# A graph network on one core: VectorE's comparisons placed between the max and sum pairs of a chunk, and b0 added from PSUM

### Which function is being tuned?

```python
h = jnp.maximum(_layernorm(x), 0.0)
feat = jnp.concatenate([h[dst], h[src] - h[dst]], axis=-1)
msg = feat @ W.T + b                                   # b is b0 in the kernel
agg = jax.ops.segment_max(msg, dst, num_segments=6250) # non-finite -> 0
x = x + relu(agg)
h = jnp.maximum(_layernorm(x), 0.0)
agg = jax.ops.segment_sum(edge_attr, dst, num_segments=6250)
m = jnp.concatenate([h, agg, u[batch]], axis=1)
m = relu(m @ W1 + b1)
m = relu(m @ W2 + b2)
x = x + m @ W3 + b3
```

### Which lines change?

The comparisons of a chunk no longer stand ahead of its waits. After each pair `beside` puts one piece: half of the low bits after pairs 0 and 2, the high bits after pair 4, and one of the node-name comparisons after pairs 1, 3, 5 and 6, where the pass has them. The gathers of a chunk are awaited together as before. The counting semaphores become one for all slots. TensorE spreads b0 over the partitions into PSUM (one more matmul), and the addition to A reads it there instead of from SBUF.

```diff
             pe.wait_ge(diag_ready, 1)
-            pe.matmul(pT[:, 1, 0:P], ones[:], diag[:], start=True, stop=True).then_inc(thr_ready, 1)
+            pe.matmul(pT[:, 1, 0:P], ones[:], diag[:], start=True, stop=True)
+            pe.matmul(pT[:, 1, P:2 * P], ones[0:1, :], b0_rows[0:1, :], start=True, stop=True).then_inc(thr_ready, 1)
...
             def histogram(i, s):
-                pe.wait_ge(onehots[s], i * 2 + 2)
+                pe.wait_ge(onehots, i * (SLOTS * 3) + s * 3 + 3)
...
-                mm.then_inc(counted[s], 1)
+                mm.then_inc(counted, 1)
...
-            dve.tensor_tensor(A, A, b0_rows[:].rearrange("p (a d) -> p a d", a=1).to_broadcast([P, NT, D]),
+            dve.tensor_tensor(A, A, pT[:, 1, P:2 * P].rearrange("p (a d) -> p a d", a=1).to_broadcast([P, NT, D]),
                               ALU.add).then_inc(dve_own, 1)
...
+            def low_bits(i, s, h):
+
+                n = CHUNK // 2
+                k0 = i * (SLOTS * CHUNK) + s * CHUNK + h * n
+                dve.tensor_tensor(
+                    oh_lo[:, s, h * n:(h + 1) * n], iota_f.rearrange("p (a q) -> p a q", a=1).to_broadcast([P, n, P]),
+                    lo_b[:, bass.ds(k0, n)].rearrange("p (k a) -> p k a", a=1).to_broadcast([P, n, P]),
+                    ALU.is_equal).then_inc(onehots, 1)
...
+            def beside(i, s, q, j):
+
+                if j == 0 and later(i):
+                    dve.wait_ge(counted, i * SLOTS + s - (SLOTS - 1))
+                if j in (0, 2):
+                    low_bits(i, s, j // 2)
+                elif j == 4:
+                    high_bits(i, s)
+                elif j < CHUNK - 1 and since(i, FIRST - 1) and not (isinstance(i, int) and i == LOOPS - 1):
+                    if s == 0 and j == 1:
+                        dve.wait_ge(names_taken, i - FIRST + 2)
+                    lo, hi = DVE_SPLIT[s]
+                    m = lo + (j // 2 if j < CHUNK - 2 else 3)
+                    if m < hi:
+                        one_hot(i + 1, 1 - q, m)
 
             def chunk(i, s, q, last=False):
                 k0 = i * (SLOTS * CHUNK) + s * CHUNK
                 on_pe = since(i, FIRST) and s >= SLOTS - ON_PE
 
-                if later(i):
-                    dve.wait_ge(counted[s], i)
-                dve.tensor_tensor(
-                    oh_lo[:, s], iota_f.rearrange("p (a q) -> p a q", a=1).to_broadcast([P, CHUNK, P]),
-                    lo_b[:, bass.ds(k0, CHUNK)].rearrange("p (k a) -> p k a", a=1).to_broadcast([P, CHUNK, P]),
-                    ALU.is_equal).then_inc(onehots[s], 1)
-                dve.tensor_tensor(
-                    oh_hi[:, s], iota_f[:, 0:NT].rearrange("p (a q) -> p a q", a=1).to_broadcast([P, CHUNK, NT]),
-                    hi_b[:, bass.ds(k0, CHUNK)].rearrange("p (k a) -> p k a", a=1).to_broadcast([P, CHUNK, NT]),
-                    ALU.is_equal).then_inc(onehots[s], 1)
-                if since(i, FIRST - 1) and not (isinstance(i, int) and i == LOOPS - 1):
-                    if s == 0:
-                        dve.wait_ge(names_taken, i - FIRST + 2)
-                    one_hots(i + 1, 1 - q, *DVE_SPLIT[s])
                 if not last:
                     dve.wait_ge(gathered[s], i * (16 * (CHUNK - 1)) + 16 * (CHUNK - 1) + 16 * FIRST if on_pe
                                 else i * (16 * CHUNK) + 16 * CHUNK)
...
                     else:
                         ins.then_inc(sum_done[s], 1)
+                    beside(i, s, q, j)
```

More of the change, by code:

```diff
@@ L220, in gnn_block @@
         const_set = sem("const_set")
-        pool_own = sem("pool_own")
         w0_ready = sem("w0_ready")
@@ L241, in gnn_block @@
         init_set = sem("init_set")
-        last_gathered = [sem(f"last_gathered{j}") for j in range(CHUNK)]
         none_set = sem("none_set")
@@ L245, in gnn_block @@
         gathered = [sem(f"gathered{s}") for s in range(SLOTS)]
+        last_gathered = [sem(f"last_gathered{j}") for j in range(CHUNK)]
         attr_in = [sem(f"attr_in{s}") for s in range(SLOTS)]
@@ L251, in gnn_block @@
         sum_done = [sem(f"sum_done{s}") for s in range(SLOTS)]
-        onehots = [sem(f"onehots{s}") for s in range(SLOTS)]
-        counted = [sem(f"counted{s}") for s in range(SLOTS)]
+        onehots = sem("onehots")
+        counted = sem("counted")
         hist_done = sem("hist_done")
@@ L1043, in _, with one_hot @@
                 split3(g)
-            def one_hots(i, q, lo, hi):
+            def one_hot(i, q, m):
                 used = NT // PERIOD * BY_DVE - 1
[L1048 to L1057, removed]
+                p, k = divmod(m, BY_DVE)
+                t = p * PERIOD + BY_ACT + k
+                if m < 2 * BY_DVE - 1:
+                    if since(i, FIRST + 1):
+                        dve.wait_ge(oh_dve_used, (i - FIRST) * used + m - 2 * BY_DVE + 2)
+                else:
+                    dve.wait_ge(oh_dve_used, (i - FIRST) * used + max(m - 2 * BY_DVE + 1, 1))
+                dve.tensor_scalar(oh_dve_at(q * (used + 1) + m), names[q], node_col[:, t:t + 1],
+                                  None, ALU.is_equal).then_inc(oh_dve_ready, 1)
@@ new lines, in oh_dve_at @@
+            def oh_dve_at(n):
+                return oh_dve[n % (2 * BY_DVE)]
+            def low_bits(i, s, h):
[5 more added lines that the diff above has]
+                    ALU.is_equal).then_inc(onehots, 1)
@@ new lines, in high_bits @@
+            def high_bits(i, s):
+                k0 = i * (SLOTS * CHUNK) + s * CHUNK
+                dve.tensor_tensor(
+                    oh_hi[:, s], iota_f[:, 0:NT].rearrange("p (a q) -> p a q", a=1).to_broadcast([P, CHUNK, NT]),
+                    hi_b[:, bass.ds(k0, CHUNK)].rearrange("p (k a) -> p k a", a=1).to_broadcast([P, CHUNK, NT]),
+                    ALU.is_equal).then_inc(onehots, 1)
+            def beside(i, s, q, j):
[12 more added lines that the diff above has]
+                        one_hot(i + 1, 1 - q, m)
```

### What did one profiled run look like?

One profiled execution on the slowest core, in us unless ns is written; L12 is line 12 of the kernel. 1 busy time (PEld: TensorE's weight loads), 2 busy tenths in 40 slices (PEclk: granted clock), 3 DMA queues, 4 the chain that ended last, 5 costly groups with the idle time before them and its releaser, 6 DMA issues.

```text
span 1141.0 us, 19522 instructions
## 1 busy us (share of the span) xinstructions
PE 805.6 (71%) x5036; PEld 457.3 (40%) x5036; DVE 895.6 (78%) x2574; ACT 857.8 (75%) x1274; POOL 839.4 (74%) x835
## 2 busy tenths in 40 slices
PE   6513676777778787787887778868778687831487
PEld 6401343444344444444444444434444343410255
DVE  7597768688788798887987879969789698766475
ACT  4562777779879798988997988978979799800375
POOL 4588777777777777777777777777777777775772
PEclk9956889889889899988998999989989899975699
DMA  7628667767778688777876787868778687674353
GB/s 194 186 62 233 182 187 213 212 185 221 221 215 245 194 242 237 206 218 211 254 230 195 227 238 217 238 181 238 230 206 244 187 255 224 201 217 144 93 150 102
DMA packets 80149, 232.00 MB, mean 203 GB/s; under 512 B 19318, under 2 KB 39286, under 8 KB 66871
## 3 DMA queue, kind: packets, MB, share of 16 engines
q1 hardware_dynamic: 53143, 174.44, 48.5%
q0 software_dynamic: 26768, 56.54, 21.7%
q10 hardware_dynamic: 144, 0.13, 0.1%
HBM read 115.40 MB, written 115.65 MB: 202 GB/s over the span
## 4 chain that ended last, share of the span: by engine, by line
POOL 65%; issue 23%; DVE 4%; DMA 4%; PE 3%; SPq 1%; DVEq 0%; ACT 0%; POOLq 0%; ACTq 0%
POOL ring L500 62%; POOL ring L529 3%; DMA ring<-B_rows,src_t 2%; DVE ring L1099 1%; DVE ring L1111 1%; SPq L390 1%; PE pM L790 1%; DVE stats L919 0%; DVE edges L1056 0%; PE pO L873 0%; DMA X<-x_dram 0%; PE pM L851 0%; PE pH L861 0%; PE pM L852 0%; DMA ring<-run_rows,end_i 0%
## 5 line engine op out<-in xcount | busy, mean ns | idle before, releaser
L500 POOL DMA_INDIRECT ring<-B_rows,src_t x760 | 774.9, 1020 | 242.9 <-issue 228.3
L790 PE MATMUL pM<-edges,AB 128*128 128x384 bf16 x2352 | 613.1, 345 | 0.0
L790 PE MATMUL pM<-edges,tiles 128*128 128x384 bf16 x1176 | 408.0, 347 | 220.3 <-DVE edges L1056 179.7
L609 ACT ACTIVATE edges<-w_both,tiles 128x384 bf16<-128x384 f32 x840 | 441.3, 601 | 99.7 <-PE pM L790 97.4
L1099 DVE SCALAR_TENSOR_TENSOR ring<-ring,drop 128x128 f32<-128x128 f32 x760 | 261.6, 344 | 121.9 <-DMA ring<-B_rows,src_t 121.9
L612 ACT ACTIVATE edges<-edges,ones 128x1920 bf16<-128x1920 bf16 x168 | 318.4, 1895 | 5.5
L790 PEld LDWEIGHTS pM<-edges,AB 128*128 128x128 bf16 x2352 | 241.3, 103 | 154.8 <-issue 36.3
L1111 DVE SCALAR_TENSOR_TENSOR ring<-ring,keep 128x128 f32<-128x128 f32 x832 | 286.6, 344 | 4.4 <-issue 4.4
L790 PEld LDWEIGHTS pM<-edges,tiles 128*128 128x128 bf16 x1176 | 120.2, 102 | 363.6 <-DVE edges L1056 222.4
L1056 DVE TENSOR_SCALAR edges<-pT,tiles 128x384 bf16<-128x384 f32 x336 | 185.4, 607 | 25.5 <-issue 24.7
L1065 DVE TENSOR_TENSOR oh_lo<-pO,lo_b 128x1024 bf16<-128x1024 f32 x104 | 126.6, 1217 | 32.0 <-issue 27.5
(11 more groups left out here) (142 smaller groups left out, 383.9 us busy)
## 6 DMA issues: line engine op xcount, KB each, us to landing
run_rows<-ring SPq DMA_DIRECT2D x103, 1024.0 KB, 5.1
ring<-edge_attr_dram SPq DMA_DIRECT2D x104, 448.0 KB
ring<-B_rows,src_t POOLq DMA_INDIRECT x760, 3.3
ring<-edge_attr_dram SPq DMA_DIRECT2D x104, 60.0 KB
X<-x_dram SPq DMA_DIRECT2D x6, 448.0 KB, 6.8
B_rows<-AB SPq DMA_DIRECT2D x7, 256.0 KB, 2.7
out_dram<-ring SPq DMA_DIRECT2D x7, 256.0 KB, 2.8
B_rows<-AB SPq DMA_DIRECT2D x7, 192.0 KB, 2.7
```

The costliest lines, as they stand in the source:

```text
L500: pool.indirect_dma_start(gat[:, s, j, :], None, B_rows, bass.IndirectOffsetOnAxis(ap=src_t[:, k0 + j:k0 + j + 1], axis=0)).then_inc(signa ...
L609: ins = act.activation(oh_act[r][:, k, :], names_sb, ACT.Abs, bias=node_neg[:, t:t + 1])
L790: mm = pe.matmul(pGT[q], B_parts[part][:, t, :], hot, start=(t == 0 and part == 0), stop=(t == NT - 1 and part == 2))
```

### What were the times without the change?

| what | value |
|---|---|
| time, median of 3 | 1141.75 us (1138.39 to 1145.14) |
| profiled execution | 1142.76 us, span 1141.0 us |
| busy: PE, DVE, ACT, POOL | 805.6, 895.6, 857.8, 839.4 us |
| chain that ended last, by engine | POOL 65%, issue 23%, DVE 4%, DMA 4%, PE 3% |
| the same, by line | POOL gathers of L500 62% |
| DVE L1099 (max) waits for gathers | 121.9 us, 35 times |
| POOL L500 waits for DVE L1099 | 3.0 us, 10 times |

### What did the forecast say?

The prediction took GpSimd's 760 gathers to bound the kernel from about 38 to 1043 us. Savings of 5.9 + 18 - 5 = 19 us gave 1123 us, range 1106 to 1142.

### What happened to the run time?

New time over old: 0.9852, so faster.

The kernel after takes 1125.61 us (median of 4 runs, 1123.53 to 1127.43) against 1143.22 us of the kernel before beside it: ratio 0.9852, 95% interval 0.9814 to 0.9890. It is 17.6 us faster; 1123 us was forecast, in a range from 1106 to 1142.

A forecast was written before the change was run, and what follows sets the result against it.

The forecast's parts named there:

- GpSimd bounds: From about 38 to 1043 us GpSimd's 760 gathers set the time, hardly ever waiting for VectorE; the change moves no gather.
- The addition: Addition of b0: read from PSUM, the gather beside it falls from 6.82 to 0.94 us, 5.9 us off the path.
- The six unrolled passes: Their 24 chunks: pieces break runs of 4.3 us into ones of 0.5 to 1.6 us, 18 us saved.
- what would be left of the pairs' delays: In the six unrolled passes' 24 chunks, 13 of about 31 us of gather delay were expected to remain.
- the preparation ahead of the pairs: Preparation other than the b0 addition: an estimated 6 us of gather delay, set apart from the chunks' 31 us.
- The looped passes: Pairs are now spread over nearly the whole chunk, so more gathers meet them: 5 us added.
- The rival: Looped passes: every gather meets a pair, loses 0.06 us more, 38 us over some 640; about 1156 us; slower given 0.12.
- the sum of 19 us: Whole kernel: 5.9 us for the addition plus 18 for the unrolled passes minus 5 for the looped ones, saved.

### Why was the prediction right, and what was off?

**The cause.** GpSimd's 760 gathers set the time, and VectorE's runs of max and sum pairs (instructions of 0.34 us, started 0.26 us apart) held them, as did its addition of b0 from SBUF. The change put comparisons that read PSUM between the pairs and b0 into PSUM, and the gathers' busy time fell by 20.2 us (774.9 to 754.7), while the span fell by 19.2. With extra copies from PSUM put between the pairs of the six unrolled passes, and nothing moved or left out, the kernel before fell from 1141.73 to 1122.04 us. The reading that the moved comparisons themselves give the gain would have made that kernel no faster. Whether such a break works because it reads PSUM or by the wait that comes with it isn't shown.

**GpSimd bounds, and takes the gain in full.** Right. The 0.30 us of issue between gathers stayed, and VectorE's longer work behind a chunk's last gather hardly made GpSimd wait: 4.9 us in all, 1.3 us at most, against 3.0 before.

**The addition, forecast at 5.9 us.** Right in size. The instruction took 6.68 us in both kernels, with a gather of 6.82 us beside it when b0 was in SBUF and gathers of 0.94 us when it was in PSUM. In the kernel before, that part alone took 5.5 us off the gathers (774.9 to 769.4 us) and 4.6 us off the time (ratio 0.9960, 0.9946 to 0.9975): the early passes shifted, and some of the freed time was lost to the runs of the next pass. The Trainium skill, page SBUF — State Buffer, section Who interferes with whom, states that a VectorE instruction with two SBUF inputs contends with a GpSimd instruction that reads SBUF, and that one with at most one SBUF input, outside its two-port modes, doesn't. With the gather's offsets read from SBUF, the trace agrees: 6.82 us against 0.94.

**The six unrolled passes, forecast at 18 us beside the addition.** Under-sized: with the addition they gained 29.5 us (13.2 in the first pass, 8.7 in the next three, 7.6 in the last two), so about 23.6 us beside it. The mis-sized term is what would be left of the pairs' delays: 13 of 31 us by the forecast, 9.0 of 33.5 us measured; the preparation ahead of the pairs, put at 6 us both before and after, cost 3.8 us before and 4.6 after. The forecast had the pieces cut runs of 4.3 us into ones of 0.5 to 1.6 us. It overlooked that a chunk's last three pairs are followed by the next chunk's first one, 2.2 us in all; this cost nothing, since a gather there went free at the seam, 0.82 us after the third of the pairs, and took 1.75 us instead of up to 4.25.

**The looped passes, forecast to lose 5 us.** Right in direction, under-sized: they lost 9.3 us (561.81 to 571.16 us for 580 gathers). The rival, that every gather there meets a pair and 38 us are lost, was right that the interleaving costs time there, at a quarter of its size, but not in how: 515 of the 580 gathers now overlapped a pair (321 before), and yet fewer lost over 0.02 us (159, before 199). Those lost more, as a pair right behind a comparison held a gather to the end of its second instruction: 25 took 1.3 to 1.5 us, none before, and 54 took 1.03 to 1.1 us, 13 before. With the comparisons put back ahead of the waits in the looped passes alone, these gathers took 562.20 us and the kernel 1117.69 us (ratio 0.9787 to the kernel before, 0.9768 to 0.9806). The two errors, 5.6 us too little gain and 4.3 us too little loss, nearly cancel; that the sum of 19 us came so close is luck in that measure, though both directions were right.

**Why the looped passes had less to gain.** The forecast took it from their rate alone, 0.963 us a gather, and gave no reason. With VectorE's 20 looped passes written out in the kernel before, its work and order unchanged, the gathers took 87.9 us more and the kernel 1230.22 us against 1141.73. So it is the form of the code, not the place in the kernel. Written out, a run of pairs lets most gathers through in its first 1.8 us (117 of 121 lost under 0.2 us) and holds nearly all that start 2.0 to 3.3 us into it (74 of 76 lost over 0.5 us); of the few early ones held, one of the first pass before, 0.85 us into a run right behind a comparison, took 4.25 us. Looped, with the pairs back to back, a gather waits for the end of one instruction, and most lose 0.07 us or less. The numbers fit together: five starts of VectorE's instructions, 0.26 us apart, are 1.31 us, as long as a gather of 0.94 us, the 0.30 us of issue and 0.07 us of waiting, so that each gather of a series comes due just ahead of an instruction's end. What ends the hold between two instructions of a loop (computed addresses and wait values are the obvious difference) stays open, and so does why the first 1.8 us of a run hold so little.

### What carries over to other kernels?

Where GpSimd's gathers are the bound, look at the spread of their durations by stage, not at the mean: a gather of 4.25 us beside many of 0.94 points at what another engine did just then. Don't let VectorE run long written-out series of instructions with two SBUF operands beside such gathers: put work that reads PSUM between them, or one operand of a long instruction into PSUM. And apply it only where the gathers are held: here the same interleaving gained 29.5 us in the unrolled passes, with the addition, and cost 9.3 us in the looped ones; the kernel that interleaved the unrolled passes alone was faster still, 1117.69 us.

### What did the runs show of the hardware that was not expected?

- The hold can outlast the single instruction. In written-out code a gather that comes late in a run of max and sum instructions waits for the run's end (2.85 us under a run from 608.01 to 612.30 us), though each instruction lasts 0.34 us; one that came 1.0 us into the same run took 0.94 us. A 0.28 us copy from PSUM with its wait ends the hold, and so does the seam between two chunks, where VectorE only waits.
- The same instructions, 0.26 us apart in both, hold gathers to the end of a run when they are written out (862.8 us for the 760) and to the end of one instruction when they are in a loop (774.9 us).
- A held gather ends 0.82 us after the instruction that held it, so it is stopped near its beginning and has most of its 0.94 us still to do.
